# First sequence normalised on VectorE, single-column work moved off it, a bank marked during warm-up, first load in halves, all queue orders rewritten

## The chip, the cores and the metric

The kernel runs on one core of one Trainium2 chip. The metric is the device time of one execution in microseconds (us), lower is better. A profiled execution gives a span, from the first to the last recorded instruction, and per-instruction records.

## What is computed

The input `x` holds 16 sequences of 512 steps with 128 features, fp32. Cut to what matters:

```python
xn  = (x - mean(x)) / sqrt(var(x) + 1e-5)                 # per step, over 128 features
r, k, v = split(xn @ W_rkv + b_rkv, 3)
k, r = exp(k), sigmoid(r)
kv = k * v
u1, u2 = scan(kv), scan(k)                                # y[t] = lam*y[t-1] + u[t], lam per feature
s  = (u1 + gamma*kv) / (u2 + gamma*k + 1e-6) * r @ W_o + b_o
g  = silu(fake_quant(xn) @ fake_quant(W_ffn).T + b_ffn)   # blocks of 32 features, fp6 grid
out = x + s * g
```

`lam = exp(-exp(nu_log))` and `gamma = exp(nu_log + gamma_log) - 1` are one number per feature, so they are columns of 128 x 1.

## The kernel before

Every sequence is one tile of 128 partitions x 512 elements: partition p holds four consecutive steps, each with 128 features. Tiles of a later stage are turned (features on partitions, 512 steps along the free axis). All 16 sequences lie in SBUF at once; rings of 4 to 8 tiles hold what is between.

The program is written by hand for five queues. On each engine a list of calls in a fixed order (lines 394 to 471 for GpSimd, 594 to 741 for VectorE, 852 to 988 for ScalarE, 1086 to 1224 for TensorE) issues the work; each call waits on semaphores for its inputs and for a free ring slot. So an engine that waits holds up all that is behind it in its list. Two more lists, TURNS and TAKEN (lines 59 to 71), give the order in which two pairs of PSUM banks are handed round: `turned_ps` for transposes, `taken_ps` for the products that ScalarE reads.

A sequence n goes through these calls:

- SyncE loads x (`load`, line 271); VectorE takes means and variances (`statistics`, line 475, two instructions).
- GpSimd makes the reciprocal deviation (`inv_std`, line 311: for the small batches variance, negated mean, power, and then `shift`, the product of the two, line 337). Statistics go in batches of sequences (0), (1), (2,3), (4 to 7), (8 to 15), the last two by a Newton step after a logarithm on ScalarE (`rough_std`, line 825).
- `normalise`: ScalarE does three quarters of the tile (line 756), GpSimd the fourth (line 340). FIRST (line 46) is 0, which means that all 16 sequences go this way.
- TensorE turns the tile (`transpose_xn`, line 1001); ScalarE copies it out (`copy_xnT`, line 767).
- TensorE multiplies by the three parts of W_rkv: `keys` (ScalarE then takes the exponential, line 782), `values` (VectorE multiplies it by k, `key_values`, line 502) and `receptance` (ScalarE, tanh, line 793).
- VectorE scans k (`scan_den`, line 510) and kv (`scan_num`, line 519). GpSimd makes gamma*k and adds it (`gamma_k`, `denominator`). gamma*kv is added to the scan in its PSUM bank `num_ps`: for even n by TensorE, a product with diag(gamma) that accumulates (line 1053), for odd n by VectorE (line 529). Such an accumulating product needs a bank that TensorE has marked as written: `arm_num` (line 1047), a matmul into the bank after `values(0)`.
- VectorE multiplies by r (`receive`), ScalarE takes 1/den through logarithm and exponential, GpSimd multiplies (`ratio`), TensorE projects (`project`).
- For the gate VectorE takes block maxima (line 483) and scales (lines 490, 496), GpSimd quantises and restores, TensorE turns and multiplies (`ffn`), ScalarE takes silu (`gates`), VectorE multiplies (`gating`), TensorE turns back (`untranspose`), and VectorE or, for sequences 2, 5, 8 and 11, ScalarE with GpSimd adds x (`residual`). SyncE stores.

ScalarE holds one function set at a time: `exp_phase` and `silu_phase` load the other (line 746), and the list groups the calls by set.

Before that come single tasks. ScalarE's queue issues five small loads into `cols` (line 750), the last of them three columns of b_rkv. VectorE takes `ffn_weights` (line 573), `out_weights` (line 589), `small_constants` (line 555, which waits for all five loads), later `gamma` (line 561) and `decay_column` (line 569, puts lam into PSUM for the scans). TensorE first runs WARM_UP = 32 transposes of the identity into `v_ps` (line 1018).

Of the kernel before, what the change touches and what calls it, by code (L numbers as in the profile page):

```python
# [5 lines left out]
def build(nc, x_in, w_rkv, b_rkv, w_o, b_o, nu_log, gamma_log, w_ffn, b_ffn, out):  # L6
# [10 lines left out]
    SEQS, L, D = x_in.shape  # L17
    P = 128
# [13 lines left out]
    WARM_UP = 32  # L32
# [13 lines left out]
    FIRST = 0  # L46

    def batch_of(batches, n):
# [6 lines left out]
    STORES = [0, 1, 2, 3, 4, 5, 6, 7, 9, 10, 8, 11, 12, 13, 14, 15]  # L55
# [8 lines left out]
    ]  # L64
    TAKEN = [
# [17 lines left out]
    with ctx:  # L83
# [81 lines left out]

        x_loaded = [sem(f"x_loaded{n}") for n in range(SEQS)]
# [8 lines left out]
        dve_consts = sem("dve_consts")  # L175
# [94 lines left out]
        def _(sp):  # L270
# [3 lines left out]
            load(0)  # L274
# [17 lines left out]
        def _(pool):  # L292
            def constants():
                nc.gpsimd.memset(ident[:, :], 0.0).then_inc(pool_consts, 1)
                nc.gpsimd.memset(minus_half[:, :], -0.5).then_inc(pool_consts, 1)
                pool.wait_ge(pool_consts, 2)
                nc.gpsimd.affine_select(out=ident[:, :], in_=ident[:, :], compare_op=ALU.not_equal, fill=1.0, base=0,
                                        pattern=[[-1, P]], channel_multiplier=1).then_inc(ident_ready, 1)

# [97 lines left out]
            normalise(0)  # L397
            normalise(1)
            inv_std(2)
            normalise(2)  # L400
            normalise(3)
            quantise(0)
            deviations(3)
            inv_std(3)
            normalise(4)
            normalise(5)
            gamma_k(0)
            normalise(6)
            normalise(7)
            quantise(1)  # L410
            dequantise(0)
            dequantise(1)
            gamma_k(1)
            denominator(0)
            gamma_k(2, 2)
            denominator(1)
            deviations(4)
            ratio(0)
            ratio(1)
            gamma_k(4, 2)  # L420
            quantise(2, 2)
            inv_std(4)
            dequantise(2, 2)
            normalise(8)
            quantise(4, 2)
            normalise(9)
            dequantise(4, 2)
            normalise(10)
            denominator(2, 2)
            normalise(11)  # L430
            normalise(12)
            denominator(4, 2)
            gamma_k(6, 2)
            quantise(6, 2)
            ratio(2, 2)
            dequantise(6, 2)
            normalise(13)
            normalise(14)
            ratio(4, 2)
            residual(2)  # L440
            gamma_k(8, 2)
            quantise(8, 2)
            denominator(6, 2)
            normalise(15)
            quantise(10, 2)
            dequantise(8, 2)
            dequantise(10, 2)
            ratio(6, 2)
            residual(5)
            denominator(8, 2)  # L450
            gamma_k(10, 2)
# [3 lines left out]
            gamma_k(12, 2)  # L455
            gamma_k(14)
            denominator(12, 2)
            dequantise(12, 2)
            ratio(10, 2)
            denominator(14)  # L460
            gamma_k(15)
            quantise(14)
            denominator(15)
            dequantise(14)
            quantise(15)
            dequantise(15)
            residual(8)
            ratio(12, 2)
            residual(11)
            ratio(14)  # L470
# [3 lines left out]
        def _(dve):  # L474
            def statistics(n):
                dve.wait_ge(x_loaded[n], 16)
                for j in range(0, TPP, 2):

                    pair = x_all[:, n, j * D:(j + 2) * D].rearrange("p (j f) -> p f j", j=2)
                    ins = nc.vector.bn_stats(stats[:, tile(n, j):tile(n, j + 2), :].rearrange("p t c -> p (t c)"), pair)  # L480
                ins.then_inc(stats_done, 1)

# [72 lines left out]
            def small_constants():  # L555
                nc.vector.memset(eps_ln_den[:, :], EPS_DEN * DEN_SCALE).then_inc(dve_consts, 1)
                dve.wait_ge(cols_loaded, 5 * 16)
                nc.vector.tensor_tensor(nu_gl[:, :], nu, gl, ALU.add).then_inc(nu_gl_ready, 1)
                nc.vector.tensor_scalar(half_br[:, :], b_r, 0.5, None, ALU.mult).then_inc(dve_consts, 1)

            def gamma():
                dve.wait_ge(gam1_ready, 1)
                nc.vector.tensor_scalar(gam[:, :], gam1[:, :], -1.0, None, ALU.add).then_inc(gam_ready, 1)
                dve.wait_ge(ident_ready, 1)
                dve.wait_ge(gam_ready, 1)
                nc.vector.tensor_scalar(gam_diag[:, :], ident[:, :], gam[:, 0:1], None, ALU.mult)\
                    .then_inc(diag_ready, 1)

# [20 lines left out]
            def out_weights():  # L589
                dve.wait_ge(wo_loaded, 16)  # L590
                nc.vector.tensor_scalar(wos_sb[:, :], wo_sb[:, :], 0.5 * DEN_SCALE, None, ALU.mult)\
                    .then_inc(wos_ready, 1)
# [12 lines left out]
            statistics(5)  # L605
            block_maxima(1)
            statistics(6)
            statistics(7)
            statistics(8)
            gamma()  # L610
            decay_column()
            key_values(0)
            statistics(9)
            scan_num(0)
            statistics(10)
            block_scales(1)
            inverse_scales(1)
            statistics(11)
            receive(0)
            scan_den(0)  # L620
            statistics(12)
            key_values(1)
            scan_den(1)
            statistics(13)
            key_values(2)
            statistics(14)
            scan_num(1)
            statistics(15)
            gamma_kv(1)
            key_values(3)  # L630
            receive(1)
            block_maxima(2)
            scan_num(2)
# [618 lines left out]
```

## Time and profile before

| | us |
|---|---|
| median of three runs | 117.94 (117.79 to 118.02) |
| the profiled execution | 117.57 |
| its span | 115.8 |
| TensorE busy in the span | 106.6 |
| VectorE busy | 105.4 |
| GpSimd busy | 99.3 |
| ScalarE busy | 99.1 |

All four compute engines are busy for 86 to 92% of the span. The page's chain that ended last gives 70% of the span to TensorE, 17% to VectorE and 5% to a DMA. A busy share of that size does not tell which engine bounds the kernel at a given moment; for that the chain in order of time and the busy time by stretch are read. "Idle before" in a row is what the engine waited just ahead of it, with the engine that ended the wait. In a fp32 product of 512 columns TensorE issues two matmul instructions.

### The profile page before, as it was taken

The numbers are of one execution on the slowest core, as the hardware profiler recorded it, in microseconds if no ns is written. First come the engines' busy times: TensorE is split into PE (matmuls) and PEld (weight loads), VectorE is DVE, ScalarE is ACT, GpSimd is POOL, SyncE is SP. The second block draws the span as 40 slices with busy tenths as digits, with TensorE's granted clock in tenths as the row PEclk, the third lists the DMA queues.
The fourth block names the chain that finished last, engine by engine and source line by source line (L and its number), as shares of the span: only waits on it lengthen the run. The fifth ranks groups of instructions, "written<-read, shape, count | busy, mean of one in ns | idle before, by whom it ended". The sixth has DMA issues, their size and how long they took to land.

```text
span 115.8 us, 1649 instructions
## 1 busy us (share of the span) xinstructions
PE 106.6 (92%) x403; PEld 59.0 (51%) x403; DVE 105.4 (91%) x171; ACT 99.1 (86%) x172; POOL 99.3 (86%) x103
## 2 busy tenths in 40 slices
PE   4947959999999999999999999999999999999970
PEld 4934434543445546463546465553654555564550
DVE  0588999989999999999999999999999999999790
ACT  4049999999999999999999999999999969998200
POOL 2289869996989999999999999999899999998600
PEclk9999999999999999999999999999999999999997
DMA  1979960000000200002002201022020002040227
GB/s 49 250 252 404 387 222 0 0 6 0 6 3 0 91 0 0 0 13 78 0 6 91 91 28 63 0 91 91 6 96 0 0 0 91 0 181 0 91 96 267
DMA packets 6024, 8.81 MB, mean 76 GB/s; under 512 B 1536, under 2 KB 1920, under 8 KB 6016
## 3 DMA queue, kind: packets, MB, share of 16 engines
q1 hardware_dynamic: 5040, 8.72, 20.5%
q10 hardware_dynamic: 976, 0.00, 0.5%
q8 instruction: 3, 0.05, 0.2%
q14 instruction: 5, 0.04, 0.1%
HBM read 4.53 MB, written 4.19 MB: 75 GB/s over the span
## 4 chain that ended last, share of the span: by engine, by line
PE 70%; DVE 17%; DMA 5%; issue 3%; SPq 2%; DVEq 1%
PE taken_ps L1016 30%; PE so_ps L1072 10%; PE turned_ps L997 9%; PE v_ps L1044 9%; DVE stats L480 6%; PE so_ps L1078 5%; PE num_ps L1058 5%; DMA wo_sb<-in_L_attn_W_o_dram 5%; DVE num_ps L526 2%; DVE kv L507 2%; DVE den L516 2%; PE turned_ps L1072 1%; SPq L272 1%; DVE own_ps L487 1%; DVE x_all L552 1%
## 5 line engine op out<-in xcount | busy, mean ns | idle before, releaser
L1016 PE MATMUL taken_ps<-xnT,wrkv_sb 128*128 128x512 f32 x64 | 32.2, 599 | 0.1
L763 ACT ACTIVATE xn<-x_all,shift,rstd 128x128 f32<-128x128 f32 x48 | 20.1, 492 | 5.5 <-POOL shift L337 5.5
L385 POOL TENSOR_TENSOR mixed<-mixed,den 128x1024 f32<-128x1024 f32 (+1 forms) x10 | 19.3, 1930 | 0.5 <-ACT den L816 0.3
L526 DVE TENSOR_TENSOR_SCAN num_ps<-own_ps,kv 128x512 f32<-128x512 f32 x16 | 19.4, 1215 | 0.0
L379 POOL TENSOR_TENSOR den<-den,gk 128x1024 f32<-128x1024 f32 (+1 forms) x10 | 19.3, 1931 | 0.0
L516 DVE TENSOR_TENSOR_SCAN den<-own_ps,k 128x512 f32<-128x512 f32 x16 | 19.1, 1206 | 0.0
L1016 PEld LDWEIGHTS taken_ps<-xnT,wrkv_sb 128*128 128x128 f32 x64 | 11.1, 190 | 12.9 <-issue 9.8
L1044 PE MATMUL v_ps<-xnT,wrkv_sb 128*128 128x512 f32 x32 | 16.5, 596 | 0.2 <-DVE kv L507 0.2
L1016 PE MATMUL taken_ps<-xdT,wdT 128*128 128x512 f32 x32 | 16.3, 596 | 0.0
L746 ACT ACT_TABLE_LOAD x12 | 15.4, 1283 | 0.9 <-PEq L1239 0.7
L356 POOL TENSOR_TENSOR q<-xn,inv_scale 128x1024 fp8e4<-128x1024 f32 (+1 forms) x10 | 15.7, 1571 | 0.4 <-DVE inv_scale L499 0.4
L363 POOL TENSOR_TENSOR xd<-q,scale 128x1024 f32<-128x1024 fp8e4 (+1 forms) x10 | 15.6, 1569 | 0.1
L480 DVE BATCH_NORM_STATS2 stats<-x_all 128x6 f32<-128x256 f32 x32 | 11.7, 414 | 4.3 <-DMA x_all<-in_L_attn_inputs_dram 4.3
L806 ACT ACTIVATE gate<-taken_ps,cols 128x512 f32<-128x512 f32 x16 | 11.1, 692 | 2.8 <-PE taken_ps L1016 2.7
L1072 PE MATMUL so_ps<-mixed,wos_sb 128*128 128x512 f32 x26 | 13.4, 598 | 0.0
L507 DVE SCALAR_TENSOR_TENSOR kv<-v_ps,cols,k 128x512 f32<-128x512 f32 x16 | 11.7, 734 | 0.5 <-PE v_ps L1044 0.5
L997 PEld LDWEIGHTS turned_ps<-ident,xn 128*128 128x128 f32 x64 | 7.6, 141 | 8.4 <-issue 6.4
L997 PE MATMUL turned_ps<-ident,xn 128*128 128x128 f32 x64 | 9.4, 275 | 2.4 <-POOL xn L348 2.2
L798 ACT ACTIVATE recept<-taken_ps,half_br 128x512 f32<-128x512 f32 x16 | 11.0, 692 | 0.2
L791 ACT ACTIVATE k<-taken_ps,cols 128x512 f32<-128x512 f32 x16 | 10.8, 689 | 0.2 <-PE taken_ps L1016 0.2
L541 DVE SCALAR_TENSOR_TENSOR mixed<-recept,num_ps 128x512 f32<-128x512 f32 x16 | 10.8, 673 | 0.2 <-PE num_ps L1058 0.2
L997 PEld LDWEIGHTS turned_ps<-ident,xd 128*128 128x128 f32 x64 | 7.7, 141 | 6.1 <-issue 5.0
(73 smaller groups left out, 188.0 us busy)
## 6 DMA issues: line engine op xcount, KB each, us to landing
x_all<-in_L_attn_inputs_dram SPq DMA_DIRECT2D x16, 256.0 KB, 6.4
out_dram<-x_all SPq DMA_DIRECT2D x16, 256.0 KB, 2.0
wrkv_sb<-in_L_attn_W_rkv_dram SPq DMA_DIRECT2D x1, 192.0 KB, 5.8
wf_sb<-in_L_ffn_weight_dram SPq DMA_DIRECT2D x1, 64.0 KB, 4.1
wo_sb<-in_L_attn_W_o_dram SPq DMA_DIRECT2D x1, 64.0 KB, 5.6
cols<-in_L_attn_nu_log_dram ACTq DMA_DIRECT2D x1, 0.5 KB, 3.5
cols<-in_L_attn_gamma_log_dram ACTq DMA_DIRECT2D x1, 0.5 KB, 3.8
cols<-in_L_attn_b_o_dram ACTq DMA_DIRECT2D x1, 0.5 KB, 4.2
```

Of the source, the lines that this page charges most:

```text
L356: nc.gpsimd.tensor_tensor(blocks(ring(q, n, m)), blocks(ring(xn, n, m)), spread(iscale(n, m)), ALU.mult, saturate=False).then_inc(q_ready, m)
L363: nc.gpsimd.tensor_tensor(blocks(ring(xd, n, m)), blocks(ring(q, n, m)), spread(scale[:, n * BPS:(n + m) * BPS]), ALU.mult).then_inc(xd_re ...
L379: nc.gpsimd.tensor_tensor(ring(den, n, m), ring(den, n, m), ring(gk, n, m), ALU.add)\
L385: nc.gpsimd.tensor_tensor(ring(mixed, n, m), ring(mixed, n, m), ring(den, n, m), ALU.mult)\
L480: ins = nc.vector.bn_stats(stats[:, tile(n, j):tile(n, j + 2), :].rearrange("p t c -> p (t c)"), pair)
L516: nc.vector.tensor_tensor_scan(den[:, n % DEN, :], lam_ps.to_broadcast([P, W]), k[:, n % KS, :], 0.0, ALU.mult, ALU.add).then_inc(den_scan ...
L526: nc.vector.tensor_tensor_scan(num_ps[:, :], lam_ps.to_broadcast([P, W]), kv[:, n % KS, :], 0.0, ALU.mult, ALU.add).then_inc(num_scanned, 1)
L763: ins = nc.scalar.activation(xn[:, n % XN, j * D:(j + 1) * D], x_all[:, n, j * D:(j + 1) * D], ACT.Identity, bias=shift[:, t:t + 1], scale ...
L997: ins = nc.tensor.transpose(in_time(turned_ps[i % 2][:, :])[:, :, j], source[:, j * D:(j + 1) * D], ident[:, :])
L1016: nc.tensor.matmul(taken_ps[i % 2][:, :], weights, moving, start=True, stop=True).then_inc(filled, 1)
L1044: nc.tensor.matmul(v_ps[:, :], wrkv_sb[:, 2 * D:3 * D], xnT[:, n % XNT, :], start=True, stop=True)\
L1072: nc.tensor.matmul(SO_BANKS[n][:, :], wos_sb[:, :], mixed[:, n % MIX, :], start=True, stop=True)\
```

## The change

- VectorE normalises sequence 0 alone, in four instructions (FIRST becomes 1): no negated mean, no shift, no share of ScalarE or GpSimd for it.
- `small_constants` and the making of gamma go to GpSimd, diag(gamma) and `out_weights` to ScalarE. The constant for the logarithm becomes a GpSimd memset at the start.
- `arm_num` goes; right behind the warm-up TensorE multiplies the identity by itself, repeated four times, into `num_ps`. WARM_UP goes from 32 to 20.
- The first x tile is loaded in two halves, the first by SyncE's queue, the second by ScalarE's queue ahead of the five column loads.
- The order of the calls on all four engines, TURNS, TAKEN and the stores is another one from the first calls to the last.

```diff
-    WARM_UP = 32
+    WARM_UP = 20
-    FIRST = 0
+    FIRST = 1
...
-            load(0)
+            sp.dma_start(x_all[:, 0, 0:2 * D], x_v[:, 0, 0:2 * D]).then_inc(x_loaded[0], 16)
...
+                nc.gpsimd.memset(eps_ln_den[:, :], EPS_DEN * DEN_SCALE).then_inc(eps_ready, 1)
...
+            def small_constants():
+                pool.wait_ge(cols_loaded, 5 * 16)
+                nc.gpsimd.tensor_tensor(nu_gl[:, :], nu, gl, ALU.add).then_inc(nu_gl_ready, 1)
+                nc.gpsimd.tensor_scalar(half_br[:, :], b_r, 0.5, 0.0, ALU.mult, ALU.add).then_inc(half_br_ready, 1)
+
+            def gamma():
+                pool.wait_ge(gam1_ready, 1)
+                nc.gpsimd.tensor_scalar(gam[:, :], gam1[:, :], 1.0, -1.0, ALU.mult, ALU.add).then_inc(gam_ready, 1)
...
             inv_std(0)
             inv_std(1)
-            normalise(0)
+            small_constants()
             normalise(1)
             inv_std(2)
+            gamma()
             normalise(2)
+            gamma_k(0)
             normalise(3)
...
             def statistics(n):
                 dve.wait_ge(x_loaded[n], 16)
                 for j in range(0, TPP, 2):
+                    if n == 0 and j == 2:
+                        dve.wait_ge(x_half, 16)
...
+            def normalise(n):
+                dve.wait_ge(stats_done, n + 1)
+                dve.wait_ge(rstd_ready, n + 1)
+                for j in range(TPP):
+                    t = tile(n, j)
+                    ins = nc.vector.tensor_scalar(xn[:, n, j * D:(j + 1) * D], x_all[:, n, j * D:(j + 1) * D],
+                                                  stats[:, t, 1:2], rstd[:, t:t + 1], ALU.subtract, ALU.mult)
+                ins.then_inc(xn_first, 1)
...
             def scan_num(n):
                 if n == 0:
                     dve.wait_ge(lam_placed, 1)
                     dve.wait_ge(num_armed, 1)
+
+                    dve.wait_ge(gam_ready, 1)
...
             statistics(0)
             statistics(1)
             ffn_weights()
+            normalise(0)
             statistics(2)
             statistics(3)
-            out_weights()
-            small_constants()
             block_maxima(0)
             statistics(4)
+            decay_column()
+            statistics(5)
             block_scales(0)
             inverse_scales(0)
...
             def load_columns():
+                act.dma_start(x_all[:, 0, 2 * D:4 * D], x_v[:, 0, 2 * D:4 * D]).then_inc(x_half, 16)
...
+            def gamma_diagonal():
+                act.wait_ge(ident_ready, 1)
+                act.wait_ge(gam_ready, 1)
+                nc.scalar.activation(gam_diag[:, :], ident[:, :], ACT.Copy, scale=gam[:, 0:1]).then_inc(diag_ready, 1)
+
+            def out_weights():
+                act.wait_ge(wo_loaded, 16)
+                nc.scalar.activation(wos_sb[:, :], wo_sb[:, :], ACT.Copy, scale=0.5 * DEN_SCALE)\
+                    .then_inc(wos_ready, 1)
...
             exp_phase()
             load_columns()
-            normalise(0)
             normalise(1)
             copy_xnT(0)
             decays()
+            out_weights()
             copy_wdT()
+            keys(0)
             copy_xnT(1)
-            keys(0)
             normalise(2)
+            gamma_diagonal()
             normalise(3)
+            copy_xnT(2)
+            keys(1)
+            copy_xnT(3)
+            logarithm(0)
...
+                four = ident[:, :].rearrange("p (a f) -> p a f", a=1).to_broadcast([P, TPP, P])
+                nc.tensor.matmul(num_ps[:, :].rearrange("p (a f) -> p a f", a=TPP), ident[:, :], four, start=True,
+                                 stop=True).then_inc(num_armed, 1)
...
             warm_up()
             transpose_xn(0)
-            transpose_xn(1)
             transpose_wd()
             keys(0)
+            transpose_xn(1)
             values(0)
-            arm_num()
             keys(1)
-            receptance(0)
             transpose_xn(2)
             transpose_xn(3)
-            gamma_kv(0)
-            receptance(1)
             values(1)
             keys(2)
             keys(3)
+            transpose_xd(0)
+            gamma_kv(0)
+            receptance(0)
+            receptance(1)
...
```

What follows in the four lists is the same set of calls in another order. In the new VectorE list `key_values(1)` stands behind `scan_num(0)` and the block maxima of sequences 1 to 3, and `key_values(2)` behind `receive(0)`; statistics of sequences 9 to 15 come later than before. ScalarE's list keeps twelve function-set loads; its end is now `keys(15)`, silu set, `gates(11)`, `receptance(15)`, two copies, `gates(12)`, `gates(13)`, exp set, `logarithm(15)`, `copy_out(11)`, `copy_xdT(15)`, `inverse(15)`, silu set, `gates(14)`, `gates(15)`, where before one silu set served `receptance(15)` and `gates(12)` to `gates(15)`.

## Rows read from the trace of the kernel before

**Rows 1.** Chain that ended last, in order of time: start, us, what

```profile
28.85 1.10 PE v_ps L1044 x2
...
36.47 1.72 PE taken_ps L1016 x4
...
109.67 0.87 PE taken_ps L1072 x2
```

**Rows 2.** Busy by stretch: PE, PEld, DVE, ACT, POOL, granted clock, DMA share, GB/s

```profile
4.00:28.72 24.72, 20.90 (x85) 11.70 (x83) 23.07 (x61) 20.92 (x45) 20.63 (x39) 1.00 0.48 166
28.72:116.00 87.28, 83.23 (x308) 44.84 (x308) 82.36 (x111) 76.94 (x127) 77.89 (x58) 0.99 0.13 49
```

**Rows 3.** Timeline of VectorE to 25 us: start, us, engine, line, what

```profile
4.12 1.48 DVE L480 BATCH_NORM_STATS2 stats<-x_all 128x6 f32<-128x256 f32 x4 [4.12 <-DMA x_all<-in_L_attn_inputs_dram]
...
6.77 0.29 DVE L586 TENSOR_TENSOR wd<-wq,wscale 128x128 f32<-128x128 fp8e4 x1
...
7.91 0.76 DVE L480 BATCH_NORM_STATS2 stats<-x_all 128x6 f32<-128x256 f32 x2 [0.18 <-DMA x_all<-in_L_attn_inputs_dram]
9.09 0.23 DVE L591 TENSOR_SCALAR wos_sb<-wo_sb 128x128 f32<-128x128 f32 x1 [0.42 <-DMA wo_sb<-in_L_attn_W_o_dram]
...
9.38 0.68 DVE L487 TENSOR_REDUCE own_ps<-xn 128x16 f32<-128x512 f32 x1
...
14.20 0.14 DVE L563 TENSOR_SCALAR gam<-gam 128x1 f32<-128x1 f32 x1
...
14.45 0.29 DVE L566 TENSOR_SCALAR gam_diag<-ident,gam 128x128 f32<-128x128 f32 x1
...
14.65 0.15 DVE L571 TENSOR_SCALAR own_ps<-lam 128x1 f32<-128x1 f32 x1
...
24.18 0.75 DVE L507 SCALAR_TENSOR_TENSOR kv<-v_ps,cols,k 128x512 f32<-128x512 f32 x1 [0.50 <-PE v_ps L1044]
```

**Rows 4.** Timeline of GpSimd, 5 to 12 us

```profile
5.42 1.03 POOL L317 TENSOR_TENSOR rstd<-var,minus_half 128x4 f32<-128x4 f32 x1
...
8.51 0.20 POOL L337 TENSOR_TENSOR shift<-negmean,rstd 128x4 f32<-128x4 f32 x1
8.70 0.96 POOL L348 TENSOR_SCALAR xn<-x_all,rstd,shift 128x128 f32<-128x128 f32 x2
...
10.20 1.64 POOL L317 TENSOR_TENSOR rstd<-var,minus_half 128x8 f32<-128x8 f32 x1
```

**Rows 5.** Timeline of ScalarE, 6 to 13 us

```profile
6.84 1.26 ACT L763 ACTIVATE xn<-x_all,shift,rstd 128x128 f32<-128x128 f32 x3 [4.84 <-POOL shift L337]
...
9.96 0.60 ACT L772 ACTIVATE xnT<-turned_ps 128x512 f32<-128x512 f32 x1
...
11.89 0.69 ACT L791 ACTIVATE k<-taken_ps,cols 128x512 f32<-128x512 f32 x1 [0.20 <-PE taken_ps L1016]
```

**Rows 6.** Timeline of TensorE, 9 to 18 us

```profile
9.29 1.42 PE L997 MATMUL turned_ps<-ident,xn 128*128 128x128 f32 x8 [2.24 <-POOL xn L348]
...
10.70 1.10 PE L1016 MATMUL taken_ps<-xnT,wrkv_sb 128*128 128x512 f32 x2
...
17.40 1.10 PE L1058 MATMUL num_ps<-kv,gam_diag 128*128 128x512 f32 x2 [1.30 <-DVE num_ps L526]
```

**Rows 7.** ScalarE's queue, last column load: DMA view (us to landing), timeline

```profile
cols<-in_L_attn_b_rkv_dram ACTq DMA_DIRECT2D x1, 1.5 KB, 6.2
...
2.62 0.46 ACTq L754 DMA_DIRECT2D cols<-in_L_attn_b_rkv_dram  x1
```

**Rows 8.** Warm-up: timeline; then by stretch PE, PEld, granted clock, DMA share, GB/s

```profile
1.56 5.49 PE L1022 MATMUL v_ps<-ident 128*128 128x128 f32 x32 [1.56 <-POOL ident L297]
...
4.50:5.00 0.50, 0.50 (x4) 0.50 (x3) 1.00 0.99 196
5.50:6.00 0.50, 0.50 (x7) 0.50 (x5) 1.00 0.65 197
```

**Rows 9.** Timeline of ScalarE, its last instruction

```profile
108.38 0.69 ACT L806 ACTIVATE gate<-taken_ps,cols 128x512 f32<-128x512 f32 x1 [1.66 <-PE taken_ps L1016]
```

More of the change, by code:

```diff
@@ L612, in _ @@
[L612 to L615, printed above, removed]
+            statistics(6)
+            scan_den(0)
+            statistics(7)
+            key_values(0)
+            statistics(8)
+            scan_num(0)
+            block_maxima(1)
+            block_maxima(2)
+            key_values(1)
             block_scales(1)
             inverse_scales(1)
[L618 to L633, printed above, removed]
             block_scales(2)
             inverse_scales(2)
-            key_values(4)
+            scan_den(1)
+            statistics(9)
+            receive(0)
+            key_values(2)
@@ L637, in _ @@
+            statistics(10)
+            scan_num(1)
             block_maxima(3)
-            receive(2)
             gating(0)
-            scan_num(3)
+            key_values(3)
+            gamma_kv(1)
+            residual(0)
             block_scales(3)
             inverse_scales(3)
-            residual(0)
+            scan_den(2)
+            receive(1)
+            statistics(11)
+            scan_den(3)
+            statistics(12)
+            scan_num(2)
+            key_values(4)
+            statistics(13)
@@ L868, in _ @@
             normalise(4)
+            normalise(5)
             receptance(1)
-            copy_xnT(3)
-            exp_phase()
-            keys(2)
-            keys(3)
-            copy_xnT(4)
-            normalise(5)
-            copy_xdT(0)
-            logarithm(0)
-            copy_xnT(5)
+            gates(0)
+            copy_xnT(4)
+            normalise(6)
+            receptance(2)
+            normalise(7)
+            copy_xnT(5)
+            receptance(3)
+            copy_xnT(6)
@@ L879, in _ @@
+            receptance(4)
+            copy_xdT(1)
+            exp_phase()
             keys(4)
-            inverse(0)
+            copy_xnT(7)
+            keys(5)
             logarithm(1)
-            keys(5)
+            keys(6)
+            logarithm(2, 2)
             inverse(1)
+            copy_xdT(2)
+            copy_xdT(3)
+            keys(7)
             rough_std(4)
-            normalise(6)
+            inverse(2, 2)
             silu_phase()
-            receptance(2)
-            gates(0)
@@ L908, in _ @@
-            copy_xnT(10)
+            gates(2)
+            normalise(10)
+            receptance(7)
+            copy_xdT(5)
+            gates(3)
+            copy_xnT(8)
+            gates(4)
+            copy_xdT(6)
+            gates(5)
+            copy_out(2)
+            normalise(11)
+            copy_xnT(9)
+            receptance(8)
+            gates(6)
+            copy_xnT(10)
+            exp_phase()
+            logarithm(4, 2)
             keys(8)
-            logarithm(2, 2)
             keys(9)
-            inverse(2, 2)
+            inverse(4, 2)
@@ L913, in _ @@
+            copy_xnT(11)
             keys(10)
-            logarithm(4, 2)
-            copy_xdT(4)
-            inverse(4, 2)
-            silu_phase()
-            gates(2)
-            receptance(7)
-            normalise(11)
-            gates(3)
-            copy_out(2)
-            gates(4)
-            normalise(12)
-            receptance(8)
+            copy_xdT(7)
+            normalise(12)
+            keys(11)
+            logarithm(6, 2)
+            copy_xdT(8)
+            inverse(6, 2)
@@ L942, in _ @@
-            receptance(11)
-            copy_out(5)
-            normalise(14)
-            gates(7)
-            copy_xnT(13)
-            normalise(15)
-            gates(8)
-            copy_xnT(14)
-            receptance(12)
-            exp_phase()
-            keys(12)
-            logarithm(8, 2)
-            inverse(8, 2)
-            copy_xnT(15)
-            keys(13)
+            copy_out(5)
+            copy_xnT(12)
+            copy_xnT(13)
+            gates(8)
+            normalise(14)
@@ L957, in _ @@
+            receptance(11)
+            gates(9)
+            exp_phase()
+            logarithm(8, 2)
+            keys(12)
+            keys(13)
+            inverse(8, 2)
+            copy_xnT(14)
+            normalise(15)
             logarithm(10, 2)
+            copy_xdT(10)
             keys(14)
-            keys(15)
-            copy_xdT(9)
+            copy_xdT(11)
             inverse(10, 2)
             silu_phase()
+            gates(10)
+            receptance(12)
+            copy_out(8)
@@ new lines, in _ @@
+            keys(13)
+            project(7)
+            transpose_xn(14)
+            transpose_xd(10)
+            values(12)
+            untranspose(7)
+            transpose_xd(11)
+            gamma_kv(10)
+            keys(14)
+            values(13)
+            ffn(10)
+            project(8)
+            transpose_xn(15)
+            receptance(12)
+            untranspose(8)
+            transpose_xd(12)
+            receptance(13)
+            receptance(14)
+            project(9)
@@ L1210, in _ @@
+            ffn(13)
             project(11)
```

426 lines of the change are left out of this document (182 added, 244 removed), and 18 rows, old and new, of tables (TAKEN, TURNS).

## The prediction

> **What bounds the kernel now.** I read the chain that ended last first, then the busy time by stretch, then the timelines of the run-up.
>
> In the chain every piece from 28.85 us to 109.67 + 0.87 = 110.54 us belongs to TensorE, some 81.7 us [rows 1]. So from 28.85 on TensorE works through its list, and the kernel can only become shorter if TensorE comes to that point sooner with the same work done, or has less to do. One product of 512 columns is 1.72 / 2 = 0.86 us there [rows 1]. Up to 28.72 it is another picture: TensorE is busy for 20.90 of 24.72 us, VectorE for 23.07 [rows 2]. The run-up belongs to VectorE, and its list sets when k, v and the scans let TensorE go on: TensorE waited 1.30 us for the first scan [rows 6]. VectorE starts at 4.12 with the first x tile, and its idle time in the stretch is 24.72 - 23.07 = 1.65 us. Of this, 0.18 us is spent waiting for the load of x(3), 0.42 for the load of wo, 0.50 for `values(2)` [rows 3], and 0.12 lies ahead of 4.12; the rest is in small gaps.
>
> In the stretch behind, VectorE is busy for 82.36 and TensorE for 83.23 of 87.28 us, GpSimd for 77.89, ScalarE for 76.94 [rows 2]. TensorE's 4.05 us idle there includes the end, where only VectorE and the last store are left. Nobody has more than a few us of slack.
>
> **The change, part by part.**
>
> *First x in halves.* Today x(0) is there at 4.12 [rows 3]. At the 196 GB/s that the DMA engines moved at that time [rows 8], 128 KB take 0.65 us, so the first half can be up to 0.65 us sooner. If both halves share the engines they end together: gain 0. The second half can also come late, behind x(1); the first statistics instruction hides 0.37 us of that (four took 1.48 [rows 3]), and 0.2 us later is my worst case. I take 0.2 us sooner, as the queue is nearly empty then, with -0.2 and 0.65 as ends. The Trainium skill, "DMA: Bandwidth & Descriptors", section "Issuing engines are not separate DMA queues", says that transfers from several queues run on the same engines and that a second queue saves only issue time. By that rule this term would be near 0, the sum 0.2 us smaller and the time 117.1; no row of this trace has two halves to decide it.
>
> *Sequence 0 on VectorE.* Today GpSimd makes the power at 5.42 to 6.45 [rows 4], ScalarE normalises from 6.84 [rows 5], and GpSimd's quarter comes only behind the power of sequence 1, at 8.70 [rows 4]; so TensorE turns xn(0) at 9.29, having waited 2.24 us [rows 6]. After: the power ends about 0.4 us sooner (0.2 from the load, 0.2 for the negated mean that is gone, priced as the shift, 0.20 [rows 4]), at 6.05. VectorE is in `ffn_weights` until 6.77 + 0.29 = 7.06 [rows 3], so that hides it. Four instructions on 128x128 with a column operand: the nearest row is diag(gamma), 0.29 alone and 0.20 to the next start (14.45 to 14.65) [rows 3]. So 0.8 us, at most 4 x 0.29 = 1.16: xn(0) is ready near 7.9 and turned at 8.0, 1.3 us sooner. That is not passed on in full: ScalarE's list has `normalise(1)` ahead of `copy_xnT(0)`. The shift of sequence 1, today at 8.51 [rows 4], comes 0.75 sooner at 7.75 to 7.95 (0.4 as above, 0.3 for a shift less); three instructions of together 1.26 [rows 5], overlapping the next by 0.1, end it at 9.13. So `copy_xnT(0)` moves from 9.96 to 9.13, `keys(0)` on TensorE from 10.70 to 9.8 [rows 6], and k(0) on ScalarE from 11.89 to 10.93, 0.96 us sooner [rows 5].
>
> *Work taken off VectorE.* `out_weights` and `small_constants` took 9.38 - 9.09 = 0.29 us, gamma and its diagonal 14.65 - 14.20 = 0.45 us [rows 3]: 0.74 together, against 0.8 that `normalise(0)` adds: a net loss of 0.06. The waits matter more. The 0.42 us for wo goes to ScalarE, which comes to it after 9.5, when it has landed (9.09). The 0.18 us for x(3) goes, since `statistics(3)` now starts after 8.5. The 0.50 us ahead of the third `key_values` goes, since the scan of k(1), a statistics pair and `receive(0)` now stand between it and the second one. That is 1.10 us. VectorE is thus ahead by 0.2 + 1.10 - 0.06 = 1.24 us.
>
> *Marking the bank.* The product that goes cost TensorE 0.86 us, but between it and the accumulation that needs it TensorE stood idle for 1.30 us [rows 6]: worth 0 as long as that idle time covers it, 0.86 at most. The new one follows the warm-up. Transposes go at 4 in half a us until 5.0 and 6 to 7 after, though the granted clock reads 1.00 (2.4 GHz) in both [rows 8]; 20 of them from 1.56 end near 5.5 and the product near 6.4, at the slow pace throughout near 7.7. Both are ahead of 8.0: 0.
>
> *Single columns on GpSimd.* `small_constants` waits for all five column loads. The last is issued at 2.62 and lands 6.2 us later, at 8.8 [rows 7]; with one more issue of 0.46 in front, 9.3. GpSimd arrives at 7.95 and idles 1.35 us; queued behind are the fourth quarter of xn(1), `inv_std(2)` and all that follows. xn(1) is then whole at 10.2; TensorE turns it after `keys(0)`, at 10.7: hidden. `inv_std(2)` needs `statistics(3)`, which end at 9.3; its power, today at 10.20 [rows 4], starts near 10.65, so sequences 2 and 3 are normalised 0.2 to 0.45 us later than now. This eats ScalarE's lead, which has only 0.58 us less to do (a tile of 1.26 - 0.1 less two 128x128 copies, 0.29 each as on VectorE); ScalarE has 10.3 us of slack later [rows 2], so I charge nothing beyond taking the smaller of two leads below. The new wait of `scan_num(0)` for gamma ends near 12.9 (10.65 + 1.64 for the power, 0.2 each for shift and gamma); VectorE, which is free at 7.9, has seven statistics at 0.7 (1.48 / 2), the maxima of sequence 0 (0.68), a scan and a product ahead of it and cannot be there before 15: 0, with 2 us of cover.
>
> *The orders.* No row prices them. I take 0. Upwards: TensorE's lead of 1.3 us and the 0.86 reach the stretch after 28.85 too. Downwards: an engine stands waiting in front of work that could run.
>
> **The sum.** VectorE's lead is 1.24 us, that of k(0), through ScalarE and TensorE, 0.96. The run-up goes through both in turns, so I take 1.0. The profiled execution took 117.57, its span 115.8; 117.57 - 1.0 = 116.57. It lies 0.37 below the median of 117.94, so against the median I forecast 116.9.
>
> **The rivals.**
>
> *GpSimd holds up the run-up: slower.* Place: its wait in `small_constants`. The last load is 384 pieces of four bytes, now behind half an x tile on the same queue. From about 9.3 on every us of later landing delays xn(1), xn(2), xn(3) and, as GpSimd's list now puts `gamma_k(0)`, `denominator(0)`, quantisation and restoring of sequence 0 ahead of `inv_std(3)`, also sequences 4 to 7. Its point of decision is a landing after 9.3 + 1.0 = 10.3; at 11.4 the kernel takes 117.94 - 1.0 + 2.1 = 119.0. For it: GpSimd has nothing else to do meanwhile. Against: at 8.8 today the same load came through under the same traffic [rows 7]. Chance 0.25.
>
> *The end gives it back: no change.* Between `gates(13)` and `gates(14)` ScalarE now has two more set loads, a logarithm, an inverse and two copies, where one set served before. Today its last instruction had waited 1.66 us for TensorE [rows 9], which covers part of them only if the exponential phases ahead come sooner. If about 1 us sticks out, the time is 117.9. Chance 0.12.
>
> *All of it reaches TensorE: faster still.* If the list before 28.85 no longer stands in VectorE's shadow, the 0.86 of the marking product counts as well: 117.94 - 1.86 = 116.1; with the load's 0.65 in place of 0.2 and the 0.55 us of small gaps left on VectorE, 115.2 at the lowest. Chance 0.10.
>
> *The change does not do what it says:* VectorE's instructions could take 0.29 each and xn(0) come at 8.25; it would still be a us sooner than 9.29. That lies inside the forecast.
>
> **How the numbers follow.** The forecast has 0.53, from 116.1 to 117.6 by itself; a measurement of this kernel can tell about 0.2% (0.24 us) from no change. Faster: 0.53 + 0.10 = 0.63; same 0.12; slower 0.25. The range goes from the best case, 115.2, to the slower rival's 119.0; a landing still later, or a worse order, is left out.
>
> **What would show it.** Right: first transposes of x near 8.0, k(0) near 10.9, the marking product ahead of 7.7, VectorE idle for about 0.6 instead of 1.65 us before it has done what it has done now at 28.7, TensorE in the chain without a gap from some 28 us on, and its last product about 1.0 us sooner. Wrong: GpSimd's first sum of columns after 10.3; k(0) no sooner than 11.5; gaps on TensorE after 30 us; ScalarE's last gate starting without a wait and later than 108.4 with `project(15)` behind it.

## The result and the profile after

The changed kernel takes 116.89 us, median of 4 runs (115.88 to 118.16), against 117.87 us before: ratio 0.9897 [0.9862, 0.9933]. The forecast was 116.9 us and faster. The profiled execution took 116.63 us with a span of 114.8, 0.94 us less than the one before. Five more rounds later gave a ratio of 0.9795 [0.9728, 0.9861], a gain of 2.4 us instead of 1.2. Some executions are longer and stand in no ratio (118.16 above; one of 186.65 us of the changed kernel at a mean granted clock of 0.57, one of 282.81 us of a variant at full clock), so the times in the experiments are medians of those that do.

So the number came out in the first comparison. The reasons did not, as the chain that ended last shows (start, us, what):

```profile
3.11 7.15 DMA cols<-in_L_attn_b_rkv_dram
11.69 1.60 POOL rstd L331
14.07 0.86 ACT xn L771 x2
15.23 1.16 ACT xn L771 x3
17.09 0.86 PE v_ps L1069 x2
...
25.94 1.10 PE so_ps L1091 x2
...
107.37 0.87 PE turned_ps L1091 x2
```

The run-up begins with the load of b_rkv, goes through GpSimd's power for sequences 2 and 3 and ScalarE's normalisation of them, and from 16.44 to 108.25 us every piece belongs to TensorE, where before this was so from 28.85 [rows 1]. VectorE has no piece in the run-up, whereas in the kernel before the chain ran through VectorE from 9.09 to 28.72, with these among its pieces:

```profile
16.13 1.13 DVE num_ps L526
...
25.61 1.13 DVE num_ps L526
```

The timeline of GpSimd, 3 to 15 us (the bracket is the idle time before and what ended it), beside [rows 4]:

```profile
7.28 0.20 POOL L351 TENSOR_TENSOR shift<-negmean,rstd 128x4 f32<-128x4 f32 x1
10.32 0.19 POOL L307 TENSOR_TENSOR nu_gl<-cols 128x1 f32<-128x1 f32 x1 [2.84 <-DMA cols<-in_L_attn_b_rkv_dram]
...
11.65 1.64 POOL L331 TENSOR_TENSOR rstd<-var,minus_half 128x8 f32<-128x8 f32 x1
13.43 0.21 POOL L351 TENSOR_TENSOR shift<-negmean,rstd 128x8 f32<-128x8 f32 x1
```

GpSimd stands for 2.84 us in `small_constants`; its power for sequences 2 and 3 starts 1.45 us later than before. This execution had an unusually late landing of b_rkv, at 10.26 us. In the other five traces in which GpSimd waits for it behind half an x tile, the sum starts at 8.75 to 9.27, here in the kernel of the run "Marking late" below:

```profile
8.99 0.19 POOL L307 TENSOR_TENSOR nu_gl<-cols 128x1 f32<-128x1 f32 x1 [1.87 <-DMA cols<-in_L_attn_b_rkv_dram]
```

ScalarE, beside [rows 5]:

```profile
9.13 0.60 ACT L780 ACTIVATE xnT<-turned_ps 128x512 f32<-128x512 f32 x1 [0.35 <-PE turned_ps L1017]
10.55 0.20 ACT L844 ACTIVATE gam<-nu_gl 128x1 f32<-128x1 f32 x1 [0.82 <-POOL nu_gl L307]
...
11.35 0.68 ACT L799 ACTIVATE k<-taken_ps,cols 128x512 f32<-128x512 f32 x1
...
13.68 1.26 ACT L771 ACTIVATE xn<-x_all,shift,rstd 128x128 f32<-128x128 f32 x3 [1.15 <-POOL shift L351]
```

VectorE to 9 us, beside [rows 3]. The first two statistics instructions are the halves of x(0), the next two are sequence 1, which waits for its load:

```profile
3.23 0.76 DVE L497 BATCH_NORM_STATS2 stats<-x_all 128x6 f32<-128x256 f32 x2 [3.23 <-DMA x_all<-in_L_attn_inputs_dram]
4.83 0.76 DVE L497 BATCH_NORM_STATS2 stats<-x_all 128x6 f32<-128x256 f32 x2 [0.84 <-DMA x_all<-in_L_attn_inputs_dram]
5.93 0.29 DVE L589 TENSOR_REDUCE wmax<-wf_sb 128x4 f32<-128x128 f32 x1 [0.34 <-DMA wf_sb<-in_L_ffn_weight_dram]
...
7.21 1.12 DVE L505 TENSOR_SCALAR xn<-x_all,stats,rstd 128x128 f32<-128x128 f32 x4
```

TensorE, with the warm-up of [rows 8] and the waits beside [rows 6]:

```profile
1.56 4.29 PE L1042 MATMUL v_ps<-ident 128*128 128x128 f32 x20 [1.56 <-POOL ident L302]
5.69 1.02 PE L1046 MATMUL num_ps<-ident 128*128 128x512 f32 x2
8.47 0.63 PE L1017 MATMUL turned_ps<-ident,xn 128*128 128x128 f32 x4 [1.76 <-DVE xn L505]
...
14.99 0.66 PE L1017 MATMUL turned_ps<-ident,xn 128*128 128x128 f32 x4 [1.29 <-ACT xn L771]
16.44 0.65 PE L1017 MATMUL turned_ps<-ident,xn 128*128 128x128 f32 x4 [0.79 <-ACT xn L771]
```

The DMA view (us from issue to landing), beside [rows 7]:

```profile
x_all<-in_L_attn_inputs_dram SPq DMA_DIRECT2D x1, 128.0 KB, 2.5
x_all<-in_L_attn_inputs_dram ACTq DMA_DIRECT2D x1, 128.0 KB, 2.6
...
cols<-in_L_attn_b_rkv_dram ACTq DMA_DIRECT2D x1, 1.5 KB, 7.1
```

Busy time by stretch, beside [rows 2] (PE, PEld, DVE, ACT, POOL, granted clock, DMA share, GB/s):

```profile
4.00:28.72 24.72, 19.81 (x74) 10.34 (x73) 22.17 (x51) 18.79 (x44) 20.25 (x36) 1.00 0.47 161
28.72:115.00 86.28, 82.49 (x309) 45.20 (x308) 82.58 (x117) 78.57 (x128) 77.80 (x61) 1.00 0.13 49
```

VectorE idles for 24.72 - 22.17 = 2.55 us in the run-up, more than the 1.65 of before and not the forecast 0.6. Where the time went is seen when TensorE is measured from its first transposes of x to its last instruction. First the kernel before, then the changed one, in the view by stretch:

```profile
9.29:112.19 102.90, 101.08 (x371) 53.70 (x371) 100.12 (x157) 96.04 (x167) 94.75 (x87) 1.00 0.16 60
```

```profile
8.47:111.23 102.76, 99.59 (x369) 53.62 (x369) 100.60 (x155) 96.40 (x168) 95.25 (x90) 1.00 0.17 64
```

In both, TensorE is the bound from the first transposes on: idle 1.82 us before, 3.17 after. The changed kernel begins 0.82 us sooner, has 1.49 us less to do (two instructions fewer: the marking product, 0.86, now lies in the warm-up; the other 0.63 lies in the durations, not in the count) and idles 1.35 us more: -0.82 - 1.49 + 1.35 = -0.96, against the measured 0.94. This is bookkeeping of one pair of executions; which part of the change brings which term it does not say.

### The profile page after: what moved, and what is told of

Read it like the earlier page. It is cut to its first block, busy times and chain, and to the rows that moved or that the text cites. A ratio compares the mean times of both kernels' runs of the same rounds, so it can differ in the third digit from the quotient of the medians.

```text
span 114.8 us, 1624 instructions
## 1 busy us (share of the span) xinstructions
PE 104.7 (91%) x391; PEld 58.0 (50%) x391; DVE 105.5 (92%) x169; ACT 98.6 (86%) x171; POOL 98.8 (86%) x104
## 4 chain that ended last, share of the span: by engine, by line
PE 80%; DMA 6%; DVE 3%; POOL 3%; ACT 3%; ACTq 2%; issue 1%; DVEq 1%; POOLq 0%
PE taken_ps L1036 34%; PE v_ps L1069 12%; PE turned_ps L1017 11%; PE so_ps L1091 10%; DMA cols<-in_L_attn_b_rkv_dram 6%; PE num_ps L1077 6%; PE so_ps L1097 5%; ACT xn L771 2%; ACTq L760 2%; DVE x_all L580 2%; PE turned_ps L1091 2%; POOL rstd L331 1%; DVE gate L575 1%; DVEq L84 1%; POOL xn L362 0%
## 5 line engine op out<-in xcount | busy, mean ns | idle before, releaser
L771 ACT ACTIVATE xn<-x_all,shift,rstd 128x128 f32<-128x128 f32 x45 | 18.8, 492 | 6.7 <-POOL shift L351 6.7
L1097 PEld LDWEIGHTS so_ps<-ident,gate 128*128 128x128 f32 x52 | 8.2, 204 | 5.7 <-DVE gate L575 2.9
```

The source lines that it names most:

```text
L771: ins = nc.scalar.activation(xn[:, n % XN, j * D:(j + 1) * D], x_all[:, n, j * D:(j + 1) * D], ACT.Identity, bias=shift[:, t:t + 1], scale ...
```

## The experiments

Two theories went in. V, the prediction's: VectorE's lead in the run-up is the gain. C: the landing of the last column load, through GpSimd, sets the run-up, and the gain has another source. Medians and ratios are of 5 rounds against the kernel before on the same chip (117.54 to 117.6 us). "After" is the changed kernel.

**After again**, to have its time beside the first three variants.

> The changed kernel once more, beside the others of this call. Both theories: 116.9 us, ratio 0.990 to the kernel before. Theory V (the prediction's): VectorE's lead in the run-up, 1.24 us, is what is gained, and TensorE passes it on. Theory C, from the chain of the changed kernel: its run-up is now set by the last column load, which landed at 10.26 us, through GpSimd and the normalising of sequences 2 and 3; what is gained is what that load leaves over. By C the time follows the landing of that load from run to run, by V it does not.

115.1 us (114.88 to 116.41), ratio 0.9795 [0.9728, 0.9861], lower than in the first comparison. The gain is there, and its size moves by about 1 us between sets of runs; differences of less than about 1 us from this kernel are therefore not shown by the times alone.

**x(0) whole**, after with the halves undone:

```diff
-            sp.dma_start(x_all[:, 0, 0:2 * D], x_v[:, 0, 0:2 * D]).then_inc(x_loaded[0], 16)
+            load(0)
...
-                act.dma_start(x_all[:, 0, 2 * D:4 * D], x_v[:, 0, 2 * D:4 * D]).then_inc(x_half, 16)
```

> The changed kernel with the first x tile in one load on SyncE's queue again, so that ScalarE's queue holds the column loads alone. x(0) should land at 4.1 us again in place of 3.2, the last column load at 8.8 in place of 10.3. Theory C: GpSimd gets to the deviation of sequences 2 and 3 about 1 us sooner (then bound by their statistics near 10.0) and the kernel is 0.7 to 1.0 us faster, 116.0. Theory V: 0.2 us of the load's lead is lost, the rest stays, 117.1; the halves are worth something.

115.41 us, ratio 0.981 [0.9758, 0.9863], beside 0.9795: no loss that can be measured. x(0) comes at 4.09 instead of 3.23, but the last column load is issued 0.48 us sooner (2.63), and GpSimd's first sum runs at 8.56 instead of 10.32 (8.75 to 9.27 in the other traces with halves). Part of what the halves give VectorE they take from GpSimd.

**GpSimd's first sum waits for two column loads alone**; the half bias, which needs b_rkv, comes later, and so does ScalarE's wait for that bias, which moves from `decays()` to `receptance(0)`:

```diff
             def small_constants():
-                pool.wait_ge(cols_loaded, 5 * 16)
+                pool.wait_ge(nu_loaded, 2 * 16)
                 nc.gpsimd.tensor_tensor(nu_gl[:, :], nu, gl, ALU.add).then_inc(nu_gl_ready, 1)
+
+            def receptance_bias():
+                pool.wait_ge(cols_loaded, 3 * 16)
...
             normalise(2)
+            receptance_bias()
             gamma_k(0)
```

> The changed kernel; GpSimd's first sum of columns waits only for the two loads it reads (a semaphore of their own), and the product that needs b_rkv stands behind the normalising of sequence 2. The loads stay as they are. GpSimd should be at its first sum at 7.5 us in place of 10.3, the deviation of sequences 2 and 3 start near 9.8 in place of 11.2. Theory C: 1.0 to 1.3 us faster than the changed kernel, 115.7. Theory V: the same within 0.2, 116.9, since VectorE's list is as before.

114.91 us (114.5 to 115.09), ratio 0.9747 [0.9698, 0.9797]. It beats the kernel before. Against after in the same set it is 0.2 us lower by the medians and 0.6 by the ratios, whose intervals overlap: a gain on the usual landing is likely and not shown. Against the profiled execution of after, with its late landing, it is 1.65 us (116.63 to 114.98), and `project(0)` starts 1.64 us sooner. The sum runs at 7.50 without a wait, the shift of sequences 2 and 3 at 11.06, and TensorE then waits for another thing:

```profile
24.30 1.10 PE L1099 MATMUL so_ps<-mixed,wos_sb 128*128 128x512 f32 x2 [0.19 <-POOL mixed L403]
```

`project(0)` waits for `ratio(0)`, the last of a row of GpSimd's work. So it did in after, though no wait is listed there: two products in a row start 0.86 us apart, which would be 25.67, and `project(0)` started at 25.94, right behind the end of `ratio(0)` at 25.80. After's GpSimd and TensorE:

```profile
24.52 1.28 POOL L399 TENSOR_TENSOR mixed<-mixed,den 128x512 f32<-128x512 f32 x1
```

```profile
24.81 1.02 PE L1069 MATMUL v_ps<-xnT,wrkv_sb 128*128 128x512 f32 x2
25.94 1.10 PE L1091 MATMUL so_ps<-mixed,wos_sb 128*128 128x512 f32 x2
```

**Sequence 0 back on ScalarE and GpSimd** (FIRST = 0, `normalise(0)` in their lists and out of VectorE's):

```diff
-    FIRST = 1
+    FIRST = 0
```

> The changed kernel with sequence 0 normalised by ScalarE and GpSimd again (FIRST 0, in front of sequence 1 on both), nothing else changed. Theory V: xn(0) is ready near 8.2, as late as on VectorE; ScalarE has 1.16 us more in front of sequence 1 and copies xnT(0) near 9.5; VectorE has 1.0 us less. Time 116.9 to 117.4. Theory C: the column load holds GpSimd to 10.3 all the same, so 116.9 within 0.2. The prediction's 1.3 us for moving this step alone would be 118.2.

115.59 us, ratio 0.9825 [0.9768, 0.9883], beside 115.1 and 0.9795: the part that the change is named after is worth nothing that can be measured. xn(0) is turned at 8.54, after's 8.47.

**All the parts in the old orders.** The four lists, TURNS, TAKEN and the stores are those of before; each moved call stands at its new engine.

> All parts of the change (sequence 0 on VectorE, columns on GpSimd, diagonal and wo on ScalarE, bank marked in the run-up with 20 transposes, first x in halves) in the order of the kernel before: TURNS, TAKEN, stores and the four lists are the old ones, with the moved calls put in at the same places as in the changed kernel. Theory V: the lead of VectorE comes with the parts, all but the 0.50 us ahead of the third kv: 0.5 to 0.9 us faster than before, ratio 0.992 to 0.996. Theory C: the column load, at 10.3, holds GpSimd ahead of sequences 1 to 3, which come about 1 us later than in the kernel before; the gain is the order's: no change to 1 us slower than before, ratio 1.000 to 1.009.

117.57 us, ratio 1.0005 [0.9978, 1.0031]. All the parts together bring nothing in the old orders. TensorE from its first transposes to its last instruction:

```profile
7.55:112.30 104.75, 100.35 (x369) 53.37 (x369) 101.00 (x155) 97.08 (x170) 95.34 (x90) 1.00 0.17 64
```

It begins 1.74 us sooner than before and ends at the same time: it idles for 4.40 us where before it idled for 1.82. The longest of its waits comes from one of the parts, GpSimd's wait for the columns, which lasts 1.57 us here and makes xn(1) late:

```profile
10.06 0.63 PE L1017 MATMUL turned_ps<-ident,xn 128*128 128x128 f32 x4 [1.87 <-POOL xn L362]
```

So the zero holds an earlier start and what that wait takes back. The parts in the old orders without that wait were not run.

**The halves alone**, put into the kernel before:

> The kernel before with the first x in halves and nothing else. x(0) lands at 3.2 in place of 4.1, the last column load near 10.3 in place of 8.8. Theory V: 0.2 to 0.9 us faster, ratio 0.992 to 0.998. Theory C: VectorE's small_constants, which waits for the columns, holds its list from 9.2 to 10.3: 0.5 to 1.0 us slower, ratio 1.004 to 1.009.

117.84 us, ratio 1.0015 [0.9984, 1.0046]: no change.

**The orders alone.** All the new orders with the old parts: FIRST 0, x(0) whole, columns, gamma and `out_weights` on VectorE, marking behind `values(0)`, 32 transposes of warm-up.

```diff
             statistics(3)
+            out_weights()
+            small_constants()
             block_maxima(0)
             statistics(4)
+            gamma()
             decay_column()
...
             values(0)
+            arm_num()
             keys(1)
```

> All the new orders (four lists, TURNS, TAKEN, stores) with the old parts: sequence 0 normalised by ScalarE and GpSimd, x(0) whole on SyncE's queue, single columns and out_weights on VectorE behind statistics(3), gamma and its diagonal on VectorE ahead of decay_column, marking product behind values(0), 32 transposes of warm-up. Order theory (the orders carry the gain, and the time is the start of project(0) plus 90.7 us): GpSimd no longer waits for a column load, shift(2,3) comes near 11.9 as before, project(0) starts at 24.3 to 24.9, time 115.0 to 115.6, ratio 0.978 to 0.983. VectorE-lead theory of the prediction (parts and orders work together, and the parts are what shortens the run-up): project(0) starts a us later than in the changed kernel, near 26.5, time 117.2, ratio about 0.997.

116.05 us, ratio 0.9879 [0.9818, 0.994]. The orders alone bring 1.4 us by the ratio, where the parts alone bring 0 and both together 1.2 in the first set and 2.4 in the later one. So the orders alone reach what the first comparison measured; whether the parts add something in the new orders is not settled, since the intervals overlap. Of the order theory's numbers the time came out 0.45 us too high. The profiled execution (117.34) can't tell how much of that is the run-up, since the clock fell in it (view by stretch, columns as above):

```profile
8.00:10.00 2.00, 0.84 (x7) 0.53 (x5) 1.57 (x8) 1.35 (x4) 1.72 (x5) 1.00 1.05 401
10.00:12.00 2.00, 1.33 (x3) 0.53 (x3) 1.83 (x9) 1.17 (x6) 1.82 (x3) 0.75 1.06 393
12.00:14.00 2.00, 2.00 (x6) 1.19 (x5) 1.50 (x6) 1.22 (x3) 1.11 (x3) 0.50 1.06 388
14.00:16.00 2.00, 2.00 (x6) 0.93 (x5) 2.00 (x5) 2.00 (x7) 1.83 (x3) 0.89 0.90 332
```

The three executions at the full clock took 115.85 to 116.05 us.

**VectorE delayed**: a second `scan_den(0)`, 1.21 us of extra work in VectorE's list, in after and in the kernel whose sum waits for two loads.

```diff
+                if n == 0:
+                    nc.vector.tensor_tensor_scan(den[:, n % DEN, :], lam_ps.to_broadcast([P, W]), k[:, n % KS, :], 0.0,
+                                                 ALU.mult, ALU.add).then_inc(spare, 1)
+                    dve.wait_ge(spare, 1)
```

> The changed kernel with the first scan of k done twice by VectorE, one instruction of 1.21 us and a wait on it more, ahead of everything that VectorE does from 13.5 us on. Theory V (VectorE's list sets the run-up): 1.1 to 1.3 us slower than the changed kernel, ratio to the kernel before 0.990 to 0.992. Theory C (the column load through GpSimd sets it; VectorE has slack): at most 0.4 us slower, ratio 0.980 to 0.984.

116.21 us, ratio 0.9889 [0.9851, 0.9927], beside after's 115.1 and 0.9795 [0.9728, 0.9861]: about 1.1 us more, V's difference rather than C's, though the intervals just touch. `project(0)` waits 0.27 us for `ratio(0)` in its trace.

> The same second scan in the kernel whose first sum of columns waits only for what it reads (ratio 0.975 without it), where the column load holds nobody up. Theory V: 1.1 to 1.3 us slower, ratio 0.985. Theory C, with ScalarE as what comes next in the run-up: up to 0.4 us slower, ratio 0.975 to 0.978.

116.26 us, ratio 0.9898 [0.9864, 0.9932]: 1.35 us more than without the scan, and the intervals lie apart, so here VectorE does count, V's number rather than C's. But it counts through GpSimd, which without the second scan already stood 0.70 us for the statistics of sequence 3 and 0.59 us for the first scan. The timelines of GpSimd and TensorE in the second kernel:

```profile
14.83 1.27 POOL L398 TENSOR_TENSOR den<-den,gk 128x512 f32<-128x512 f32 x1 [1.58 <-DVE den L552]
...
24.05 1.27 POOL L404 TENSOR_TENSOR mixed<-mixed,den 128x512 f32<-128x512 f32 x1
```

```profile
25.47 1.10 PE L1104 MATMUL so_ps<-mixed,wos_sb 128*128 128x512 f32 x2 [0.21 <-POOL mixed L404]
```

`denominator(0)` stands 1.58 us for the scan, and `ratio(0)`, behind it in GpSimd's list, is late by as much as `project(0)` is.

**x(0) whole where no column load holds GpSimd.**

> The kernel in which GpSimd's first sum waits for two of the column loads alone (114.91 there, ratio 0.975), with x(0) whole on SyncE's queue. If the halves gain time once no column load holds GpSimd: VectorE starts at 4.1 instead of 3.4, statistics(3) end and with them shift(2,3) come 0.6 to 0.7 us later, project(0) near 24.9, time near 115.55, ratio 0.980. If x(0) is not what the run-up waits for, as in the changed kernel itself, where the whole tile cost nothing: time 114.9, ratio 0.975.

115.37 us, ratio 0.9811 [0.9766, 0.9855], against 114.91 and 0.9747 [0.9698, 0.9797] in the other set: between the two expectations, and the intervals overlap. The shift of sequences 2 and 3 is 0.65 us later (11.71), as expected, but `project(0)` only 0.08 (24.38). That the halves are worth something here is likely and not shown.

**Marking late, warm-up of 32** (both as before, all else as after):

> The changed kernel with the marking product behind values(0) again and 32 transposes of warm-up. By the prediction both are worth 0: TensorE idles 1.3 us ahead of the turns of xn(2), which hides the product, and the warm-up ends before xn(0) is there; time that of the changed kernel, 115.8 to 116.6, project(0) as long behind shift(2,3) as there (12.5 us). If the idle time does not hide it: up to 0.86 us later, 116.7 to 117.5, with project(0) 13.4 us behind shift(2,3).

115.37 us, ratio 0.9793 [0.975, 0.9836]; after's ratio is 0.9795. `project(0)` at 24.80 lies 12.54 us behind the shift of sequences 2 and 3, after's 12.51. Worth 0, as predicted.

**`quantise(1)` behind `ratio(0)`**, in the kernel whose sum waits for two loads:

```diff
             inv_std(3)
-            quantise(1)
...
             ratio(0)
+            quantise(1)
```

> The kernel in which GpSimd's first sum waits for two of the column loads alone, with quantise(1) (1.05 us on GpSimd) moved behind ratio(0). If GpSimd's list alone sets the start of project(0) (24.30 there): 1.0 us sooner, time 113.9, ratio 0.966. If TensorE's own list is as late (it waited 0.19 us for ratio(0) there): project(0) at 24.1, time 114.75, ratio 0.973.

115.14 us, ratio 0.9771 [0.9731, 0.9812]: no better than 114.91. `ratio(0)` came 1.24 us sooner (21.65) and `project(0)` 0.88 us (23.42), but the rest took 0.5 us more: behind it the chain goes through VectorE up to the gate of the first sequence, which TensorE turns back:

```profile
22.85 1.13 DVE num_ps L559
23.98 0.53 DVE own_ps L518
...
25.01 0.74 DVE gate L580
25.80 0.75 PE so_ps L1105 x4
```

Over the kernels in the new orders one number holds. The profiled execution's time less the start of `project(0)`:

| kernel | shift(2,3) | project(0) | time | difference |
|---|---|---|---|---|
| after | 13.43 | 25.94 | 116.63 | 90.69 |
| x(0) whole | 11.66 | 24.47 | 115.43 | 90.96 |
| two loads | 11.06 | 24.30 | 114.98 | 90.68 |
| FIRST = 0 | 12.37 | 24.84 | 115.59 | 90.75 |
| scan twice | 11.85 | 25.40 | 116.08 | 90.68 |
| two loads, scan twice | 11.19 | 25.47 | 116.12 | 90.65 |
| two loads, x(0) whole | 11.71 | 24.38 | 115.31 | 90.93 |
| marking late, warm-up 32 | 12.26 | 24.80 | 115.51 | 90.71 |
| two loads, quantise(1) late | 11.13 | 23.42 | 114.64 | 91.22 |

In all but the last, TensorE goes through the rest of its list in 90.65 to 90.96 us, so what comes first in the run-up counts only as far as it moves `project(0)`. The orders alone fit too: 117.34 - 26.38 = 90.96, so the dip of the clock lies ahead of `project(0)`. That start is set by the later of two lists. In six kernels (after, FIRST = 0, marking late, two loads, and both with the second scan) it comes 0.14 to 0.15 us behind the end of `ratio(0)` on GpSimd. In the other three (both with x(0) whole, and quantise(1) late) it comes 0.86 to 0.88 us behind the start of TensorE's product before it, as in a row without a stop. In after and in two loads the two lists lie within 0.4 us of each other.

## Why the prediction was right in its number and wrong in its reasons

*"The run-up belongs to VectorE, and its list sets when k, v and the scans let TensorE go on"*: this step failed. VectorE idles more than before, and is in no piece of the run-up's chain in the changed kernel. Rows 2 were read as a bound because 23.07 of 24.72 us were busy, and the chain of the kernel before did run through VectorE. But TensorE, taken from its first transposes, had only 1.82 us of idle time in the whole kernel, so beside an earlier first transpose no lead of VectorE could give more than that. The chain came to VectorE at 28.85 through a wait of 0.24 us:

```profile
28.85 1.10 PE L1044 MATMUL v_ps<-xnT,wrkv_sb 128*128 128x512 f32 x2 [0.24 <-DVE kv L507]
```

The part of V that stood is that a later scan delays the kernel, through `denominator(0)` and `ratio(0)`.

*VectorE's 1.10 us of waits that go*: others came in their place, 0.84 us for x(1) and 0.34 for the gate's weights in the rows of VectorE, and 0.91 for a later x tile at 11.16.

*First x in halves, 0.2 us*: mis-sized, 0.89 us (4.12 to 3.23), and worth nothing in the time that can be measured, by the run with the tile whole. The Trainium skill, "DMA: Bandwidth & Descriptors", section "Issuing engines are not separate DMA queues", has it that a second queue saves only issue time. The landing does not agree: the first statistics row starts at 3.03 to 3.43 in the ten traces with halves and at 4.09 to 4.12 in the four without, and an issue takes 0.4 us. The time agrees, as far as it can be measured.

*xn(0) turned at 8.0, k(0) at 10.93*: 8.47 and 11.35. VectorE began `normalise(0)` at 7.21, not 7.06, behind the waits for x(1) and for the weights. The four instructions took 1.03 us to the next start, between the 0.8 and the 1.16 given. And the step left out that `decays()` stands in ScalarE's list between `copy_xnT(0)` and `keys(0)`, and waits for GpSimd's sum: ScalarE stood 0.82 us there.

*Marking worth 0*: right, by the run that put it and the warm-up back. The warm-up ended at 5.85 and the product at 6.71, forecast 5.5 and 6.4: the 20 transposes kept the slow pace, 4.29 / 20 = 0.21 us each, to their end.

*Single columns on GpSimd, "I charge nothing"*: the wait was sized rightly for the usual landing, forecast 9.3, at which GpSimd's sum starts at 8.75 to 9.27 in five traces. In the execution that was profiled first the landing was 10.26, GpSimd waited 2.84 us, not 1.35, and this set the run-up: 1.64 us at `project(0)` against the kernel without the wait. On the usual landing the times put the charge at 0.2 to 0.6 us, which is not clear of the noise. The slower rival had its place and its cause right, and in that execution its sign (the first sum after 10.3) was met; its price was wrong, since the forecast had the whole gain pass through the work that it holds up.

*The orders, 0*: the term that carried the result. Orders alone 1.4 us, parts alone 0, with the wait for xn(1) in it. "No row prices them" was true, but a bound could be read: with all the rest equal, TensorE's 1.82 us of idle time behind its first transposes, and the time before these, are what an order can give. Why the new order leaves TensorE fewer stops was not taken apart call by call; that stays open.

*The end gives it back*: did not happen. ScalarE's last two gates start at 106.74, without a wait but before 108.38 [rows 9]; TensorE stays without a gap to the end.

So the number was right by luck, twice. In the sum of -1.0 two errors cancelled: a gain of VectorE (1.24) that was not there, and a gain of the orders, less what the column load took back, that was put at 0. And the comparison itself fell on the side of the forecast: the later set's median of 115.1 lies at the lowest case of the forecast, 115.2 (its own terms, 116.1 less 0.45 and 0.55, make 115.1).

## What to carry to other kernels

Measure the suspected bound from the first instruction that does its real work to its last: an engine with under 2 us of idle time in 103 is the bound, and every other engine's lead counts only as far as it moves that engine's start or fills those gaps. Give each wait only the loads that its instruction reads: one wait for five loads stood 0.3 to 2.8 us here, depending on when the slowest of them landed. When a change rewrites orders and moves work, try the two apart: here the named part was worth nothing that could be measured. And take a second profile before a late landing in the first is called typical.

## What the runs showed of the hardware

A load of 1.5 KB in 384 pieces took 5.3 to 6.2 us to land in thirteen traces and 7.15 in one, against 2.5 to 2.9 us for the 128 KB that are issued ahead of it on the same queue in ten of the traces. With the 128 KB ahead it took 5.3 to 6.1 (and the one 7.15), without 5.5 to 6.2.

In the profiled execution with the orders alone the granted clock fell to 0.50, the lower level of 1.2 GHz, between 12 and 14 us, after 2 us in which TensorE had been busy for 0.84 and two for 1.33; it was back at 1.00 at 16. The execution took 117.34 us where those at full clock took 116.0: 1.3 us for an estimated 3.4 us at the lower level (half of the stretch at 0.75, all of that at 0.50, a fifth of that at 0.89). In the kernel before, TensorE was busy for 0.63 us from 8 to 10 us, less still, and kept the full clock, so what brings the fall is open.
